# Layer 1's attention scores as two row tiles of 64 partitions

**Profiler page.** One profiled execution on the slowest core, in us unless ns is written; L12 is line 12 of the kernel. 1 busy time (PEld: TensorE's weight loads), 2 busy tenths in 40 slices (PEclk: granted clock), 3 DMA queues, 4 the chain that ended last, 5 costly groups with the idle time before them and its releaser, 6 DMA issues. The chain is left out here.

```text
span 1765.3 us, 33545 instructions
## 1 busy us (share of the span) xinstructions
PE 1562.4 (89%) x9456; PEld 946.3 (54%) x9488; DVE 1398.4 (79%) x4428; ACT 1166.8 (66%) x2401; POOL 564.8 (32%) x1241
## 2 busy tenths in 40 slices
PE   4699999989958979999759984999999999999987
PEld 2345445569734434666425643666665666566654
DVE  5688888832364557888499978999999999999981
ACT  3177777755306223333469974999999999999963
POOL 2056664436554420000013311323332333233330
PEclk8599999999769998999879996999999999999988
DMA  6511110031312210000201110011101110111000
GB/s 186 167 30 37 36 37 22 15 117 34 105 37 78 90 54 0 0 0 0 64 24 31 26 31 19 20 37 36 36 19 36 36 36 18 36 36 37 13 25 13
DMA packets 54210, 73.95 MB, mean 42 GB/s; under 512 B 11585, under 2 KB 29763, under 8 KB 54020
## 3 DMA queue, kind: packets, MB, share of 16 engines
q1 hardware_dynamic: 52037, 68.38, 13.9%
q0 software_dynamic: 2048, 4.20, 0.8%
HBM read 38.99 MB, written 25.03 MB: 36 GB/s over the span
## 5 line engine op out<-in xcount | busy, mean ns | idle before, releaser
L1619 PE MATMUL a_ps_s<-a_k,a_q 128*128 128x512 f32 (+3 forms) x768 | 302.5, 513 | 48.2 <-DVE a_sc L1956 42.2
L1665 PE MATMUL a_ps_o<-a_kT,a_v 128*65 128x512 f32 (+3 forms) x768 | 293.5, 492 | 3.1 <-DVE g_x L2086 3.1
L1647 PE MATMUL a_ps_t<-g_ident,a_sc 128*128 128x128 f32 x1152 | 227.1, 281 | 1.2 <-ACT a_short L1841 1.2
L1841 ACT ACTIVATE a_short<-a_sc,a_cutoff 128x128 bf16<-128x128 f32 (+7 forms) x256 | 182.7, 762 | 62.2 <-DVE a_cutoff L2065 62.2
L1965 DVE SCALAR_TENSOR_TENSOR a_below<-a_sc,a_centre,a_side 128x640 f32<-128x640 f32 (+7 forms) x256 | 213.6, 836 | 6.5 <-POOL a_centre L1767 5.4
L1956 DVE TENSOR_SCALAR_CACHE_REDUCE a_sc<-a_ps_s,g_search 128x1024 f32<-128x1024 f32 (+7 forms) x256 | 207.1, 809 | 14.0 <-PE a_ps_s L1621 13.7
L752 DVE TENSOR_REDUCE a_top<-a_ps_row 128x1 f32<-128x512 f32 (+3 forms) x384 | 196.2, 553 | 25.9 <-PE a_ps_row L590 20.5
L1831 ACT ACTIVATE a_trash<-a_sc,a_search 128x1024 bf16<-128x1024 f32 (+7 forms) x256 | 195.7, 766 | 30.9 <-DVE a_sc L1956 30.3
L1649 PE MATMUL a_ps_t<-a_minus,a_short 128*128 128x128 bf16 x1152 | 212.6, 221 | 0.0
L1619 PEld LDWEIGHTS a_ps_s<-a_k,a_q 128*128 128x128 f32 x768 | 131.5, 195 | 146.5 <-issue 88.7
L716 ACT ACTIVATE a_prob<-a_ps_col 128x1024 f32<-128x1024 f32 (+7 forms) x256 | 159.3, 650 | 72.5 <-PE a_ps_col L603 69.4
(11 more groups left out here) (286 smaller groups left out, 3093.7 us busy)
## 6 DMA issues: line engine op xcount, KB each, us to landing
a_v<-g_v SPq DMA_DIRECT2D x32, 260.0 KB, 4.0
q1turned<-p_full SPq DMA_DIRECT2D x32, 256.0 KB, 2.0
a_q<-q1turned SPq DMA_DIRECT2D x32, 256.0 KB, 3.5
a_k<-k1turned SPq DMA_DIRECT2D x32, 256.0 KB, 4.3
stack<-p_parts SPq DMA_DIRECT2D x12, 256.0 KB, 3.6
stack<-ls_parts SPq DMA_DIRECT2D x12, 256.0 KB, 4.0
le_q<-stack SPq DMA_DIRECT2D x32, 96.0 KB, 2.2
le_k<-stack SPq DMA_DIRECT2D x32, 96.0 KB, 2.2
```

What stands on the lines that cost most here:

```text
L1619: pe.matmul(ps_s[:, j % 2, c:c + w], q[:, a.p, i * P:width], k[:, a.p, c:c + w], start=True, stop=True)
L1647: pe.matmul(out, sc[:, a.slot, OFF[i] + c * P:OFF[i] + (c + 1) * P], g.ident[:, :], is_transpose=True, start=True, stop=False)
L1665: m = pe.matmul(ps_o[0:VW1, lo // HALF, (lo % HALF) * P:CH], v[:, a.p, c, :], kT[:, (a.p + x) % 2, at * P:to * P], start=(c == 0), stop=(c ...
L1841: act.activation(short[:, cols(i)], sc[:, a.slot, cols(i)], ACT.Relu, scale=-STEEP, bias=cutoff[:, a.p, i:i + 1]).then_inc(gated, 1)
```

**Starting point.**

| | us |
|---|---|
| median of 3 runs | 1770.11 |
| lowest and highest run | 1763.87, 1770.68 |
| the profiled execution, its time | 1767.07 |
| the profiled execution, its span | 1765.3 |
| TensorE busy | 1562.4 (89%) |
| VectorE busy | 1398.4 (79%) |
| ScalarE busy | 1166.8 (66%) |
| GpSimd busy | 564.8 (32%) |
| all products of q and k in layer 1 (768 records) | 302.5 |
| all copies of scores by VectorE (256) | 207.1 |

**Reference program.**

```python
q, k = apply_rope(q, cos, sin), apply_rope(k, cos, sin)       # (2, 16, 1024, 64), (2, 4, 1024, 64)
k, v = jnp.repeat(k, 4, axis=1), jnp.repeat(v, 4, axis=1)
scores = jnp.einsum('bhqd,bhkd->bhqk', q, k) / np.sqrt(64)
scores = jnp.where(causal_mask, NEG_INF, scores)
threshold = jax.lax.top_k(scores, 64)[0][..., -1:]
scores = jnp.where(scores < threshold, NEG_INF, scores)
out = jnp.einsum('bhqk,bhkd->bhqd', jax.nn.softmax(scores, axis=-1), v)
```

**Modification.** q and k are loaded into both halves of the partitions. The columns of a tile are split in two halves (the tile of 128 stays whole): the first half is made from the lower 64 partitions into one bank of `ps_s`, the second from the upper 64 into the next bank. VectorE reads the two banks by one instruction. The clearing of the upper halves and its semaphore go.

```diff
-        ps_s = r.ps("ps_s", [P, 2, S])
+        ps_s = r.ps("ps_s", [P, 2, 2, CH])
...
+        def parts(i):
+            banks = 2 if i else 1
+            return banks, (i + 1) * P // banks
...
-                    sp.dma_start(q[0:DH1, p, :], qs).then_inc(qk_in[p], 16)
-                    sp.dma_start(k[0:DH1, p, :], ks).then_inc(qk_in[p], 16)
+                    for b in range(2):
+                        sp.dma_start(q[b * DH1:(b + 1) * DH1, p, :], qs).then_inc(qk_in[p], 16)
+                        sp.dma_start(k[b * DH1:(b + 1) * DH1, p, :], ks).then_inc(qk_in[p], 16)
...
-                        pe.wait_ge(qk_in[a.p], a.pair * 32 + 32)
+                        pe.wait_ge(qk_in[a.p], a.pair * 64 + 64)
...
-                    for c in range(0, width, CH):
-                        w = min(CH, width - c)
-                        pe.matmul(ps_s[:, j % 2, c:c + w], q[:, a.p, i * P:width], k[:, a.p, c:c + w],
-                                  start=True, stop=True)
-                    pe.matmul(ps_s[:, j % 2, width - P:width], g.identb[:, :], maskq[:, :],
+                    banks, half = parts(i)
+                    for b in range(banks):
+                        rows = slice(b * DH1, (b + 1) * DH1)
+                        pe.matmul(ps_s[:, j % 2, b, 0:half], q[rows, a.p, i * P:width],
+                                  k[rows, a.p, b * half:(b + 1) * half], start=True, stop=True)
+                    pe.matmul(ps_s[:, j % 2, banks - 1, half - P:half], g.identb[:, :], maskq[:, :],
                               start=False, stop=True, skip_group_check=True).then_inc(s_ready, 1)
...
-                pe.wait_ge(blank, 2)
...
-                        after(did(pool.memset(k[DH1:P, :, :], 0.0)))
-                        pool.sem_inc(blank, 1)
...
-                act.wait_ge(blank, 2)
...
-                    dve.tensor_scalar(sc[:, a.slot, cols(i)], ps_s[:, j % 2, 0:(i + 1) * P], floor, None,
+                    banks, half = parts(i)
+                    dve.tensor_scalar(sc[:, a.slot, cols(i)].rearrange("p (b w) -> p b w", b=banks),
+                                      ps_s[:, j % 2, 0:banks, 0:half], floor, None,
                                       ALU.subtract, ALU.max, accum_out=peak[:, a.slot, i:i + 1]).then_inc(s_kept, 1)
...
-                        dve.memset(q[DH1:P, :, :], 0.0).then_inc(blank, 1)
```

More of the change, by code:

```diff
@@ L1529, in attend_layer1 @@
         v_in = [r.sem(f"v_in{i}") for i in range(2)]
-        mask_in, table_in, blank = r.sem("mask_in"), r.sem("table_in"), r.sem("blank")
+        mask_in, table_in = r.sem("mask_in"), r.sem("table_in")
         s_ready, s_kept, step = r.sem("s_ready"), r.sem("s_kept"), r.sem("step")
@@ L1799, in section @@
                     made[0] = 0
-                    if is_at(n, FIRST_LATE):
-                        after(did(pool.memset(k[DH1:P, :, :], 0.0)))
-                        pool.sem_inc(blank, 1)
                     if is_at(n, 0):
```

**After the run.** The kernel needs nearly the same time, 0.42% less.

Over 19 runs of each kernel the median went from 1770.11 us to 1761.01 us (1759.18 to 1765.35). The ratio on record is 0.9958, with a 95% interval of 0.9950 to 0.9967 (the two medians alone give 0.9949): a small gain, clear of noise. The profiled execution took 1762.38 us, its span is 1760.4 us, 4.9 us less than the span before.

What follows compares the result with a forecast made beforehand. VectorE was taken as the bound: 1 to 3 us won in the steady stretch, 2 to 4 at the start against 2 to 3 for loads, under 1 for clearing; some 3 us less than 1770, so 1767 us, range 1755 to 1779.

Steps and rivals of the forecast that it cites:

- Side by side or only half: Layer 1's score products: two row tiles fully side by side save 39 us of 200; only second pass meeting first, about 20.
- the slack: TensorE, 1100 to 1300 us: busy time freed by faster score products, 20 to 39 us, which VectorE doesn't get.
- VectorE sets the pace: Layer 1's attention, 1100 to 1300 us: VectorE's 198.06 us busy of 200 are work of its own and bound the time.
- its idle time is the cap: Steady stretch of some 620 us: VectorE's 1.94 us idle per 200 limits the gain to about 6 us; 1 to 3 expected.
- The start of the stage: Layer 1's attention: VectorE waits 13.5 us for scores at the start; faster scores may return 2 to 4 us there.
- the loads' price: Start of the stage: four more 256 KB loads of q and k, ahead of mask and tables, cost perhaps 2 to 3 us.
- A falling clock as the way to the slower side: Layer 1's attention: TensorE busy only 80 to 88%, granted clock falls to about 0.91, heads grow 0.3 us, time 1780 us.

**Why the prediction came near, and which step failed.**

The change makes the scores of layer 1 in two row tiles that run side by side. The forecast was 1767 us with a range of 1755 to 1779; measured was 1761.01, against 1770.11 before. The time lies in the range, but most of the gain came by a way that the prediction did not have.

**The main cause.** The kernel became 0.42% faster because one VectorE instruction in most heads no longer waits for GpSimd; the runs put all or most of the gain down to that. TensorE's freed time helped by shifting GpSimd (below), not by itself. The instruction is the mark of the 256-column tile, which prepares scores for the sort and reads two operands from SBUF. Before, it started together with a 128x128 sum of GpSimd and took 735 ns; after, the sum is nearly over, and the mark takes 490 ns. VectorE is busy 198.06 us of 200 in both kernels and sets the pace, so a head's period (from one head's first copy of scores to the next head's) fell by the same 0.24 us, from 25.22 to 24.98. With the old scores and three small GpSimd operations moved behind that sum, the mark was 476 ns and the kernel took 1763.44 us (ratio 0.9967) with TensorE full. With the row tiles and GpSimd's chain made 0.33 us later, the mark was 736 ns and the kernel took 1769.69 us (ratio 1.0004) with TensorE relieved.

**Side by side or only half (left open; the slack was over-sized).** The prediction left it open whether the two halves overlap in both passes. They do: their products start within 0.01 us of each other in both passes, an 896-column tile takes 1.12 us to the next instead of 1.62, and the products' rows fell from 78.4 to 49.2 us in 200. But the prediction took 20 to 39 us off TensorE's busy time, and that fell by 7.8 us (196.14 to 188.32). Taken as one, the old products covered 72.9 us, of which neighbouring products' records overlapped a part, and that part stayed.

**VectorE sets the pace (right), and its idle time is the cap (the step that failed).** The prediction read VectorE's 198.06 busy us as work of its own, took the idle 1.94 us as all that could be won, "at most about 6 us" over the steady stretch, and expected 1 to 3 of it. The idle time didn't move at all. The time came out of the busy time: a record can contain the wait for another engine, and the form's mean gave it away, 735 ns for 256 columns against 595 for 384. From the head at 1080 us to the last it gave 4.35 us. That the number lies under the 6 us is chance.

**The start of the stage (a gain, with the loads' price over-sized).** The prediction set 2 to 4 us from faster scores against 2 to 3 us for the doubled loads ahead of the tables. In the profiled executions the stage's first load of q was issued 1.63 us later after the change (856.83 for 855.20 us); this is not the change's doing as far as the runs show, since the kernel with the row tiles and the later GpSimd chain issued it at 855.23. Counted from that load, the first tile was copied after 10.08 us instead of 8.92, so the loads' price was nearer 1.2 us. From the first tile to the head at 1080 us it took 213.60 us instead of 216.66, 3.1 us less, of which two fewer collisions of the mark account for some 0.5. VectorE's waits for scores fell there only from 13.5 to 12.6 us, so what the rest came from was not isolated, and it stands on one execution of each kernel.

**A falling clock as the way to the slower side (its condition did not come).** The prediction asked what happens with TensorE busy only 80 to 88%. In the steady stretch it stayed busy 188.32 us of 200, and the granted clock stayed at 1.00, 2.4 GHz. At the start of the stage, from 860 to 960 us, TensorE was busy 65.01 us of 100 instead of 74.29, and the granted clock was 0.76 instead of 0.85; what that cost was not isolated.

**Why GpSimd came earlier** is read from the traces. GpSimd's chain starts when ScalarE has ended its last count, and in ScalarE's order that follows an exponential that waits for TensorE's turning of a tile. Before, that exponential began 0.39 us after VectorE's copy of the 768-column tile began (1213.12 and 1212.73 us), after 0.22 us of waiting for TensorE; after, 0.08 us (1211.91 and 1211.83), without a wait. It goes with the scores: with the old scores and GpSimd's operations moved it was 0.36 to 0.44 us in most heads of the steady stretch, with the row tiles and the later chain 0.08 in most. So TensorE's freed time did act, as a shift of 0.3 us between two engines that are not TensorE.

**What stays open.** The two profiled spans differ by 4.9 us, the medians by 9.1; the ratio's interval stands for 6 to 9 us. Executions of one kernel may differ in how many heads collide: the profiled execution before has 24 collisions in 32 heads, the one after has 2. With the row tiles and two more small GpSimd operations just ahead of the sum, the profiled execution with 2 collisions took 1761.36 us and the others at least 1766.69. Collisions were not counted beyond the profiled executions. At some 0.25 us each, 32 of them are worth 8 us (an estimate from the mark's 735 and 490 ns), so a small rest of the gain may have another cause.

**What to carry to other kernels.**

On the engine that sets the pace, compare an instruction's mean with the same instruction on a larger tile before its busy time is taken for work: idle time is no cap on a gain while records hold waits. When two engines hold each other up and run in a fixed rhythm, a change anywhere that shifts one by some tenths of a microsecond can win or lose more than the change itself; moving a small operation may bring it without the change.

**What the runs showed of the hardware.**

A VectorE instruction with two SBUF operands and a GpSimd operation that met it held each other up: 735 against 476 ns for the mark, and 0.69 to 0.89 us against 0.23 or 0.24 for a flag of 8 columns on GpSimd that met a mark. The Trainium skill, SBUF — State Buffer, section Who interferes with whom, says that a VectorE instruction with two SBUF inputs contends with a GpSimd instruction that reads SBUF, and that whoever issues first blocks the other; these traces agree on the contention, but the records' starts don't tell who was first, as the mark's record began first in either case. Which of the two waited hung on hundredths of a microsecond: in all 59 heads of these traces in which the sum's record began 0.05 or 0.06 us behind the mark's, the mark waited, and of the 22 with 0.07 or 0.08 us the sum waited in 20 and the mark in 2.

Products on 64 partitions, run one after the other, cost more than whole ones: 1.86 us for an 896-column tile instead of 1.62. The weights for the whole array that follow were loaded 0.46 us after the last of these products had started (1439.99 and 1439.53 us); between whole products they were loaded as the last one started (1210.18). With both halves of the scores made from the lower 64 partitions, a head's period was 26.68 us instead of 25.22, and the kernel took 4% longer than before (1838.92 us), its loads being doubled too.
